# A recurrent kernel without the idle TensorE products in its steps

**Profiler page.** How to read it: one execution, slowest core, us unless ns; L and a number is a source line. 1 busy time by engine, 2 the same in 40 slices (tenths; PEclk the granted TensorE clock), 3 DMA queues, 4 the chain that set the end, 5 groups by cost and what they waited for, 6 DMA issues and landing times.

```text
span 225.1 us, 9603 instructions
## 1 busy us (share of the span) xinstructions
PE 220.0 (98%) x3569; PEld 195.8 (87%) x3569; DVE 193.3 (86%) x1172; ACT 165.1 (73%) x835; POOL 7.3 (3%) x18
## 2 busy tenths in 40 slices
PE   8999999999999999999999999999999999999995
PEld 8889888889988888888988888888988898989895
DVE  3878999999989898889989899898888898878893
ACT  4878877887768776877768776887769776577752
POOL 5410000000000000000000000000000000000000
PEclk9999999999999999999999999999999999999999
DMA  6920000000000000000000000000000000000000
GB/s 206 385 97 7 0 3 4 3 1 4 3 26 0 4 4 0 28 3 3 3 26 3 3 1 4 26 4 0 3 26 6 0 3 4 23 3 4 4 26 23
DMA packets 3368, 5.51 MB, mean 24 GB/s; under 512 B 558, under 2 KB 2138, under 8 KB 3322
## 3 DMA queue, kind: packets, MB, share of 16 engines
q1 hardware_dynamic: 3314, 4.90, 6.3%
q10 hardware_dynamic: 8, 0.01, 0.0%
HBM read 3.85 MB, written 1.05 MB: 22 GB/s over the span
## 4 chain that ended last, share of the span: by engine, by line
PE 94%; DVE 3%; issue 1%; ACT 0%; DVEq 0%
PE RH L1588 12%; PE O L1109 9%; PE F L1087 9%; PE RH L1196 8%; PE Z L1196 7%; PE O L1026 6%; PE RH L1195 3%; PE F L1093 3%; PE Z L1237 3%; PE RH L1233 2%; PE RH L1048 2%; PE Z L1222 2%; PE O L1002 2%; PE Z L1195 2%; PE Z L1211 2%; PE L L1059 2%
## 5 line engine op out<-in xcount | busy, mean ns | idle before, releaser
L1588 PEld LDWEIGHTS RH<-state,whh_neg 128*128 128x128 f32 x256 | 38.1, 188 | 11.3 <-DVE state L939 2.1
L1588 PE MATMUL RH<-state,whh_neg 128*128 128x16 f32 x256 | 45.8, 255 | 0.3 <-DVE state L939 0.2
L480 ACT ACTIVATE r_early<-O 128x16 f32<-128x16 f32 x127 | 23.3, 183 | 23.7 <-PE O L1026 19.6
L515 ACT ACTIVATE RH<-RH 128x16 f32<-128x16 f32 x128 | 21.5, 168 | 19.3 <-PE RH L1196 17.1
L943 DVE TENSOR_TENSOR_SCAN parts<-factors,state 128x32 f16<-128x32 f32 x128 | 28.7, 224 | 4.5
L939 DVE SCALAR_TENSOR_TENSOR state<-r_early,state 128x16 f32<-128x16 f32 x128 | 22.6, 176 | 10.9 <-ACT r_early L480 9.7
L510 ACT ACTIVATE keep<-z_sb 128x16 f32<-128x16 f32 x128 | 28.2, 220 | 2.3
L958 DVE TENSOR_TENSOR m_lo_part<-m 128x16 f16<-128x16 f32 x128 | 22.4, 175 | 4.4
L484 ACT ACTIVATE factors<-RH 128x16 f32<-128x16 f32 x128 | 23.7, 185 | 3.2
L956 DVE TENSOR_TENSOR m<-keep,RH 128x16 f32<-128x16 f32 x128 | 21.9, 171 | 2.5 <-ACT RH L515 1.5
L643 DVE SCALAR_TENSOR_TENSOR hid_lo<-F,hid_hi 128x256 f16<-128x256 f32 x56 | 23.4, 417 | 0.0
(11 more groups left out here) (310 smaller groups left out, 957.5 us busy)
## 6 DMA issues: line engine op xcount, KB each, us to landing
w_sb<-w SPq DMA_DIRECT2D x2, 512.0 KB, 5.0
outT<-res SPq DMA_DIRECT2D x7, 128.0 KB, 1.9
xs_sb<-xsT SPq DMA_DIRECT2D x1, 640.0 KB, 6.8
ffn_sb<-ffn SPq DMA_DIRECT2D x2, 256.0 KB, 3.4
first_sb<-first SPq DMA_DIRECT2D x1, 279.0 KB, 3.0
second_sb<-second SPq DMA_DIRECT2D x1, 256.0 KB, 3.9
xs_sb<-xsT SPq DMA_DIRECT2D x1, 256.0 KB, 4.2
gru_sb<-gru SPq DMA_DIRECT2D x1, 256.0 KB, 4.8
```

The costliest lines, as they stand in the source:

```text
L480: nc.scalar.activation(r_early[:, p, :], early_r[:, at], ACT.Sigmoid).then_inc(early_made, 1)
L1588: mm(c_out, whh_neg[:], state[:, slot(step), :, 1], start=False, stop=False, skip_group_check=True)
```

**Timings so far.**

- time, median of 3: 227.51 us (227.34 to 227.55)
- profiled execution, its own time: 226.92 us
- its span in the trace: 225.1 us
- PE busy (matmul): 220.0 us, 98%
- PEld busy (weight load): 195.8 us, 87%
- DVE busy: 193.3 us, 86%
- ACT busy: 165.1 us, 73%
- granted TensorE clock, mean: 1.00 of full speed

**Reference program.**

```
B, T, C = 16, 128, 128
# layer 0
c  = gelu(x @ W.T + low-rank(x, side) + bias)             # exact gelu
x1 = x + (relu(c @ Wq1.T + b1) @ Wq2.T + b2)              # Wq: ternary
# layer 1: a recurrence over the 128 tokens, then experts
def step(H, xs):
    Z = sigmoid(xz + H @ Whz.T + bhz)
    R = sigmoid(xr + H @ Whr.T + bhr)
    H_tilda = tanh(xh + R * H @ Whh.T + bhh)
    H_new = Z * H + (1.0 - Z) * H_tilda
    return H_new, H_new @ Whq.T + bhq
Y   = scan(step, h0, x1)
e   = argmax(Y @ router_w.T + router_b)                   # 1 of 32
out = x1 + relu(relu(Y @ w1[e] + b1[e]) @ w2[e] + b2[e])
```

**Modification.** All calls of `stream` are taken out, with their helpers. That is 98 idle products of 256 columns: 34 in chunk 0, 4 in each of chunks 1 to 4, 8 in chunk 5, 18 in chunk 6 and 22 in steps 0 to 4 of chunk 7. `spare_passes` also waited for `z_made`, and `spare_hidden` for `ffn_relu`; these waits go with them. `warm_up` stays. Nothing that is computed depends on these products. In the excerpt, lines with # name the function that the following lines belong to.

```diff
-            def stream(out, passes):
-                for _ in range(passes):
-                    mm(out, gru_hi[:, WHR, :], gru_hi[:, WHZ:WHZ + 2, :], start=False, stop=False,
-                       skip_group_check=True)
-            def spare_passes(k, t, passes):
-                if passes:
-                    pe.wait_ge(z_made, k * STEPS + t + 1)
-                    stream(Z_bank[k % 2][:, N:2 * N], passes)
-            def spare_hidden(k, t, passes):
-                if t > 1:
-                    pe.wait_ge(ffn_relu, k * NF + t - 1)
-                stream(F_bank[t % 2][:, N:2 * N], passes)
-            def spare_logits(passes):
-                stream(L_bank[:, N:2 * N], passes)
...
             def first_before(t, step):
-                if t < 4:
-                    stream(Z_bank[1][:, N:2 * N], 1)
...
                 if t == 5:
-                    spare_logits(1)
...
-                if t == 7:
-                    spare_logits(3)
...
-                if t in (11, 12):
-                    spare_logits(2)
...
                 if t == 13:
                     low_rank(3, 1)
-                    spare_logits(1)
...
# first_behind
-                spare_passes(0, t, (1, 1, 1, 1, 1, 3, 0, 1, 0, 0, 1, 4, 1, 4, 1, 1)[t])
# before
                     if k < K - 2:
                         pre_full(k + 2, slice((t - 1) * 128, t * 128))
-                    else:
-                        spare_hidden(k, t, 3)
...
-                if t == 3:
-                    spare_hidden(k, t, 2)
...
-                    elif k < K - 2:
-                        spare_logits(2)
                     else:
                         make_route()
# behind
-                if t in (1, 3):
-                    spare_passes(k, t, 1)
...
                 if t in (4, 5):
                     if k < K - 2:
                         pre_low_rank(k + 2, t - 4)
-                    else:
-                        spare_passes(k, t, 3)
...
                     if low:
                         low_rank(k + 3, 0)
-                    else:
-                        spare_passes(k, t, 2)
...
-            def spare_hidden_last(passes):
-                stream(F_bank[0][:, N:2 * N], passes)
             def last_before(t, step):
-                if t < 4:
-                    spare_hidden_last((1, 1, 4, 4)[t])
# last_behind
-                    spare_passes(K - 1, t, 1)
...
-                if 0 < t < 5:
-                    spare_passes(K - 1, t, (0, 3, 3, 2, 3)[t])
```

**Predicted.** The prediction took the kernel as a loop in time, 1.58 us from one product of m to the next. It summed 227.5 + 6.0 for two clock falls - 0.5 for path time = 233.0 us, range 226.8 to 239.5.

**Outcome.** Change in run time: +5.9%.

The kernel without the idle products takes 241.99 us (239.16 to 243.61) against 227.50 us (227.12 to 227.68) before: 14.5 us more, ratio 1.059 (95% interval 1.056 to 1.062). These are medians of six executions each; the ratio leaves out the two slowest of the changed kernel, over 1.5% above its fastest, and over the other four the rise is 13.8 us. The profiled execution took 239.16 us, its span is 237.4 us, 12.3 us more than before.

The account below looks back on a forecast made before the run.

Parts of the forecast that it names:

- The idle products lie in slack: All chunks: nearly all of the 98 idle products' 10.8 us of TensorE's time fills waits, such as for m.
- A little of them lies on the path, 0.5 us: Step 1 of chunk 7, perhaps some of chunk 0: idle products lengthen the loop; 0.5 us taken off.
- The clock will fall in steps 11 to 13 of chunk 0 and steps 2 and 3 of chunk 7: TensorE was expected to drop from 2.4 to 1.2 GHz there, with few wide products or seven and six lost.
- A fall lasts four steps: Each stretch at low clock was taken as two light and two full steps, costing +3.0 us; two falls were counted.
- A full step costs +1.2 us at half rate, a light one +0.3: Full: seven wide products (0.77 us) and 17 small (0.47), all doubled without slack; light: three products on its loop, estimated.
- the sum: Whole kernel: two falls, +6.0 us, less 0.5 us for idle products on the path, added to 227.5 us.

**Why the direction was right and the time 9 us short.**

The main cause of the outcome is TensorE's clock. Without the idle products it falls to 1.2 GHz for 54.7 us of a span of 237.4 us, in chunks 0, 6 and 7, and the steps in those stretches are together 11.6 us longer; the steps of chunks 2 to 5, at 2.4 GHz, take the same time as before. With all 98 put back at their places, with their waits and weight loads, but 16 columns wide in place of 256, the kernel still took 242.6 us, with these falls and one short one more, so neither order nor waits make the time.

Point by point:

- **The idle products lie in slack.** Right. The 24 in chunks 1 to 5 taken out alone left the time at 227.46 us against 227.46.
- **A little of them lies on the path, 0.5 us.** Too much. Steps 0 and 1 of chunk 7 went from 1.68 and 1.65 us to 1.65 and 1.63, and steps 1 and 2 of chunk 0 from 1.74 and 1.73 to 1.73 and 1.74. That is 0.05 us in these four.
- **The clock will fall in steps 11 to 13 of chunk 0 and steps 2 and 3 of chunk 7.** Both are weak places: with the 21 idle products of steps 7 to 15 of chunk 0 given up the clock fell in step 12 (229.75 us), and the changed kernel's fell in chunk 7 at about 205.2 us, in step 2. But this step of the prediction missed two others. In the changed kernel the clock fell already in step 3 of chunk 0; the eight idle products of steps 0 to 3 given up alone did it (230.07 us). And it fell in chunk 6, which loses 18 of them. The prediction had looked only for steps with few wide products; these have real wide or fp32 work. But the profile shows TensorE busy 3.41 of 3.50 us ahead of the first fall, and 3.45 in the same window before, where the clock held. So a PE column near full was no sign that the clock would hold.
- **A fall lasts four steps.** This is the step that failed most. The prediction took two light and two full ones and had no row for it. The stretches lasted 30.7, 13.7 and 10.3 us, 54.7 in all, where two falls of four steps at the prediction's costs would be about 19 us (eight steps of 1.58 + 0.75). In chunk 0 the clock did not return until chunk 1. That the missing products also delay the return is shown: with eight of chunk 0's 34 given up the low stretch was 6.8 us in the trace and, by the mean clocks, some 7 to 14 us in four executions; with all 34 given up it was 37.6 us in one trace and 30.7 in another.
- **A full step costs +1.2 us at half rate, a light one +0.3.** Over-sized, the full step two- to threefold. Step 4 of chunk 7 went from 1.58 to 2.02 us and step 5 from 1.57 to 2.21 (+0.44 and +0.64); the light steps 2 and 3 went from 1.58 to 1.77 (+0.19). The prediction had doubled the spacing of the 17 small products too (0.47 us). It did not move: ten of them take 0.26 us at 1.2 GHz and 0.25 at 2.4. Only the wide ones doubled, 0.11 to 0.21 us. The prediction also counted seven wide ones in the step that it read, step 4, and three of those are idle products that the change takes out. The four left stand ahead of the state's product, which the candidate needs, and so it starts 1.09 us behind m in place of 0.71. Where three real wide ones follow behind, as in step 5, TensorE does not wait at all, and these count too.

The Trainium skill, "TensorE: Matmul & The Clock Gate", section "Wait — 56ns, not 53.3ns?", says that starts of successive products are never closer than about 25 ns however few columns they have. The trace agrees at both clocks, with 0.03 us between products of 16 columns. Had the cost of the small products been left alone, the full step would have come out at +0.77 us in place of +1.24, beside +0.64 measured where it does hold seven wide ones.

The two errors, of the length and of the cost, ran against each other, so the total is nearer than either of them; that part is luck. Twenty-nine steps ran wholly or in part at the low clock where the sum had eight, and each cost 11.6 / 29 = 0.40 us where the sum had 0.75. The count won: 11.6 us in the profiled execution against 6.0.

The same page, section "HAM oscillation — how this bites in real kernels", gives as its rule that TensorE must not sit idle too long. Read alone it would have this kernel keep its clock, since before the first fall there was no idle stretch worth the name (0.09 us in 3.5). The measurement decides: here a nearly unbroken row of products, most of them of 16 columns, did not keep the clock from falling.

The executions of the changed kernel are far apart, 239.16 to 243.61 us, where those of before lie within 0.6 us. Their mean clocks mostly go with it: 0.885 at 239.16 us, 0.865 at 241.23 and 241.40, 0.858 at 242.57, 0.852 at 243.61; only the 0.873 at 242.93 us does not fit. By these the low stretches add up to some 55 us in the fastest and 72 in the slowest (estimate: twice the share lost, times the span, which gives 54.6 for the profiled one, where the trace has 54.7). So how long the clock is low differs from one execution to the next, and the profiled one has the least of it. That goes with 12.3 us in the trace beside 14.5 us in the medians. What decides the length in a given execution stays open.

**What to carry to other kernels.**

In a kernel that is a chain of short steps, with waits of TensorE in each, idle products in the waits can be worth the trouble: here they are worth 6% of the time and cost nothing that shows. Read the granted clock, never the busy share, to see whether they are needed, and expect this only in some places. Of the 98 here, 24 given up alone changed nothing in the median and eight given up alone cost 2.8 us, which only taking them out group by group told. When a loss of clock is priced, double the wide products that stay, those ahead of the loop's next product in TensorE's order first, leave those of 16 columns as they are, and take off what TensorE waits in the step. Price the length of the stretch with a wide range, since it is the larger unknown.

**What the hardware showed that was not expected.**

- The clock fell with TensorE's records busy for 3.41 of 3.50 us, and held with 3.45 of 3.50. The idle products with 16 columns and a full weight load each did not hold it (242.6 us); the same with 256 columns did (227.5 us).
- Products of 16 columns with a weight load each keep their spacing of 0.03 us at 1.2 GHz; products of 256 columns go from 0.11 to 0.21 us.
- A low stretch lasted 30.7, 37.6 and 44.4 us in three traces, with TensorE's records busy 97% of the shortest (29.63 of 30.70 us). For that long, a nearly unbroken row of the kernel's own products did not bring the clock back.
- The cost of the low stretches was 1.9 us in the steps for 6.8 us of it (eight idle products out), 2.5 us for 13.7 us (steps 7 to 15 of chunk 0 without them) and 11.6 us for 54.7 us (all 98 out): about 0.2 to 0.3 us for each microsecond.
